# A selective-scan kernel on one core: side work for the next pass, cut into pieces and spread over 128 steps

## The chip, the cores and the metric

One Trainium2 chip, of which the kernel uses one core. The metric is the device time of one execution in microseconds; lower is better.

## What is computed

The layer takes `x` (16 sequences of 256 positions, 256 channels) and a condition, and returns a tensor of the same shape. Cut to what matters:

```python
def _ssm(h, in_w, xproj_w, dt_bias, A_log, Dskip, out_w):
    xz = h @ in_w                      # 256 -> 1024
    xs, z = jnp.split(xz, 2, axis=-1)
    xs = jax.nn.silu(xs)
    proj = xs @ xproj_w                # 512 -> 512 + 64 + 64
    dt = jax.nn.softplus(proj[..., :D_INNER] + dt_bias)
    Bm = proj[..., D_INNER:D_INNER + D_STATE]
    Cm = proj[..., D_INNER + D_STATE:]
    A = -jnp.exp(A_log)
    def step(hst, ins):
        dt_t, B_t, C_t, x_t = ins
        dA = jnp.exp(dt_t[:, :, None] * A)
        hst = hst * dA + (dt_t * x_t)[:, :, None] * B_t[:, None, :]
        y_t = jnp.einsum('bds,bs->bd', hst, C_t)
        return (hst, y_t)
    ...
    return y * jax.nn.silu(z) @ out_w
h, gate = _adaln(x, c, adaln_mamba_w, adaln_mamba_b)
h_fwd = _ssm(h, ...)
h_bwd = jnp.flip(_ssm(jnp.flip(h, 1), ...), 1)
x = x + gate * (h_fwd + h_bwd)
h, gate = _adaln(x, c, adaln_mlp_w, adaln_mlp_b)
return x + gate * (jax.nn.silu(h @ mlp_w1) * (h @ mlp_w2) @ mlp_w3)
```

Everything is float32.

## The kernel before

The main phase makes 16 passes: 8 pairs of sequences, each forward and backward. A pass has 8 chunks of 32 positions with 16 steps each, so 128 steps, numbered 0 to 127 here. One step scans 16 channels of one pair over 32 positions: one VectorE scan of 128 x 1024 elements (L866) with `dA` (the decay, from ScalarE) and `u` (the inputs, from TensorE in PSUM).

Per step, each engine does this, in this order in its own queue, then takes the next piece of side work:

- TensorE (`step`): four products that inject `u` for step j (L1008), between them two products that make the exponents for step j+2 in a PSUM bank (L1021), then four that add up outputs `y` of the half chunk before (L1040). It waits until scan j-2 has ended.
- ScalarE (`one_pass`): `put_carry` writes the carried state into `u` (L793), `decay` makes the exponentials of step j+2, a small one for the carry (L774) and a large one (L775) for each of two halves; at steps that are multiples of 8 it also copies `y` out (L786). Steps 0 to 15 of a pass have no carry.
- GpSimd, per pair of steps: it spreads dt (L525) and u (L534) over the diagonals that TensorE multiplies with, makes two carry inputs (L561, L566), and at fixed places the C weights (L547) and the first inputs of the next chunk (L553).
- SyncE issues all transfers, and holds its queue until what a transfer needs is there.

The side work is the unit of the next pass: sixteen jobs of xz (8 blocks of 128 channels, 4 of xs and 4 of z, times 2 sequences; two products each), eight of dt and two of bc (four products each, in two halves), five of transposes (`turn_inputs` 0 to 3, `turn_b`), and in even passes the normalised next input with two transposes (`turn_x`). ScalarE takes each result out of its bank (`take_xz`, `take_dt`, `take_bc`, `take_ut`, `take_bt`) and applies tanh, exp or ln; GpSimd multiplies by the sigmoid (`times_sigmoid`) and finishes the softplus in three pieces and u in a fourth (`softplus`). Each engine's `unit` is a generator, and `yield` stands for one step: `next(side, None)` at a step's end runs it up to the next `yield`. GpSimd starts it at step 4.

Three PSUM banks turn between exponents and jobs. `share_banks` deals them by a table of the slots: at each step two exponent products of the step after next take the bank that comes free first, then a job takes one for as many steps as the table says.

```python
                if slot + 2 < PASSES * JP:
                    give(("e", 2 * (slot + 2) + h), slot + 0.9 + 0.25 * h)
            ...
                    if slots:
                        give(("job", n), slot + slots + 0.2)
```

A product waits in `free_bank` for whoever held the bank before it: for `exp_done` of an earlier exponential, or for `freed` of an earlier job. In before, blocks of xz stand at steps 0, 3, 6 and so on to 45, dt at 48, 51, 60, 63, 72, 75, 84, 87 (second half in the next step), bc at 54 and 57. The tanh of the sigmoid and the ln of the softplus are in different function tables of ScalarE; `preload_act_table_set` loads one.

Of the kernel before, what the change touches and what calls it, by code (L numbers as in the profile page):

```python
# [6 lines left out]
ALU = mybir.AluOpType  # L7
# [51 lines left out]
def main_phase(nc, x, cond, w_mod, b_mod, w_in, w_xp, dt_bias, a_log, mod, scr):  # L59
# [4 lines left out]
    with ctx:  # L64
# [49 lines left out]
        pre = sb("b_pre", [P, T])  # L114
# [3 lines left out]
        nd = sb("b_nd", [P, T])  # L118
# [58 lines left out]
        clamped = sem("b_clamped")  # L177
# [36 lines left out]
        def job_slots(q):  # L214

            base, at = first_job(q), {}
            for i in range(SILUS):
                for b in range(CB):
                    at[6 * i + 3 * b] = (base + 2 * i + b, 1)
            for j in range(JB):  # L220
                for b in range(CB):
                    at[DT_SLOT[j] + 3 * b] = (base + DT_JOB[j] + b, 2)
                at[UT_SLOT[j]] = (base + UT_JOB[j], 1)
            for b in range(CB):
                at[BC_SLOT + 3 * b] = (base + BC_JOB + b, 2)
# [56 lines left out]
        with nc.Block() as block:  # L282
            @block.sync
            def _(sp):
# [10 lines left out]
                def unit(q):  # L295
# [56 lines left out]
                    put_ut(3)  # L352
                    yield
# [92 lines left out]
            def _(pool):  # L446
# [26 lines left out]
                def softplus(q, j):  # L473
# [9 lines left out]
                    pool.wait_ge(sz_stored[j], (q + 1) * 16)  # L483
                    nc.gpsimd.tensor_tensor(sd[:, j, :], pre[:, :], nd[:, :], ALU.add).then_inc(dt_made, 1)
# [1017 lines left out]
```

## Time and profile before

| | |
|---|---|
| median of 3 runs | 5379.84 us (5379.78 to 5382.82) |
| profiled execution, its own time | 5380.16 us |
| span of its trace, first to last instruction | 5378.4 us |
| busy | TensorE 91%, VectorE 88%, GpSimd 70%, ScalarE 63% |

Busy shares are means over the whole span, which has three parts: a prologue until the first scan, the 2048 scans, and the output phase. An idle time before an instruction is given as [idle <-who ended it]. Scans that follow each other undisturbed overlap by 0.08 us in the rows (each lasts 2.26, the starts are 2.18 apart), so a scan that comes late by x shows an idle time of x less 0.08.

### The profile page before, as it was taken

The page shows a single profiled execution, that of the slowest core. Times are in us where ns is not written, and L with a number is a line of the kernel's source. Part 1 is how long each engine was busy: PE and PEld are TensorE (multiplying, and loading weights), DVE is VectorE, ACT ScalarE, POOL GpSimd, SP SyncE. Part 2 cuts the span into 40 slices and gives each one's busy share as a digit, 9 for nine tenths or more (in the row PEclk, how much of TensorE's full clock was granted, in tenths as well). Part 3 has the DMA queues.
Part 4 walks back from the last instruction along what each step waited for, and adds up shares of the span by engine and source line. Part 5 has one row for each costly group of instructions (what it writes and reads, how often), then busy time and mean ns, then how long its engine had stood idle before and what let it go on. Part 6 is the DMA issues. An engine that isn't in the chain of part 4 may idle for free. (4 is left out here: it accounts for less than half of the span.)

```text
span 5378.4 us, 130410 instructions
## 1 busy us (share of the span) xinstructions
PE 4902.5 (91%) x44784; PEld 2509.1 (47%) x44784; DVE 4725.0 (88%) x2419; ACT 3391.5 (63%) x11482; POOL 3758.3 (70%) x6613
## 2 busy tenths in 40 slices
PE   6999999898989999898999999898999999886898
PEld 4544444454544444454544444454544444443444
DVE  2989899999999998999989899999999999997443
ACT  4767667676767666676767667676767667563111
POOL 4777777777787877787777777777777877775211
PEclk8999999999999999999999999999999999998999
DMA  3111111111111111111111112111111111112452
GB/s 105 51 49 51 59 37 61 41 51 52 52 51 49 59 37 60 41 51 49 53 50 50 54 39 64 41 51 49 53 50 46 59 37 43 35 27 93 153 158 66
DMA packets 433144, 306.74 MB, mean 57 GB/s; under 512 B 215921, under 2 KB 336241, under 8 KB 432497
## 3 DMA queue, kind: packets, MB, share of 16 engines
q1 hardware_dynamic: 428272, 294.39, 18.1%
q8 instruction: 349, 5.72, 0.4%
q10 hardware_dynamic: 4224, 4.19, 0.2%
q14 instruction: 299, 2.44, 0.1%
HBM read 187.27 MB, written 111.15 MB: 55 GB/s over the span
## 5 line engine op out<-in xcount | busy, mean ns | idle before, releaser
L866 DVE TENSOR_TENSOR_SCAN b_hs<-b_dA,b_u 128x1024 f32<-128x1024 f32 x2048 | 4538.7, 2271 | 291.5 <-ACT b_u L793 207.4
L1021 PE MATMUL b_ex<-b_dd,b_aw 32*128 32x512 f32 x8192 | 2688.8, 648 | 50.2 <-ACT b_dA L775 21.8
L1008 PE MATMUL b_u<-b_ud,b_bw 32*128 32x256 f32 x16384 | 2354.9, 403 | 318.0 <-DVE b_hs L866 300.8
L775 ACT ACTIVATE b_dA<-b_ex 128x496 f32<-128x496 f32 x4096 | 2294.8, 590 | 156.6 <-PE b_ex L1021 152.4
L1008 PEld LDWEIGHTS b_u<-b_ud,b_bw 32*128 32x128 f32 x16384 | 1448.9, 186 | 1197.2 <-issue 689.8
L1040 PE MATMUL b_y<-b_hs,b_cw 128*32 128x256 f32 x16384 | 1320.9, 393 | 2.3 <-DVE b_hs L866 2.3
L525 POOL TENSOR_TENSOR b_dd<-b_dr,b_mask 128x512 f32<-128x512 f32 x1024 | 1074.9, 1050 | 224.5 <-DVE b_hs L866 209.6
L793 ACT ACTIVATE b_u<-b_hin 128x32 f32<-128x32 f32 x1792 | 365.7, 204 | 1300.4 <-PE b_u L1008 1056.7
L534 POOL TENSOR_TENSOR b_ud<-b_ur,b_mask 128x512 f32<-128x512 f32 x1024 | 1085.4, 1060 | 0.1
L561 POOL TENSOR_TENSOR b_hm<-b_first,b_hs 128x32 f32<-128x32 f32 x1792 | 483.6, 270 | 573.7 <-ACT b_first L774 550.7
L1021 PEld LDWEIGHTS b_ex<-b_dd,b_aw 32*128 32x128 f32 x8192 | 834.9, 185 | 90.5 <-ACT b_dA L775 52.9
L1040 PEld LDWEIGHTS b_y<-b_hs,b_cw 128*32 128x32 f32 x16384 | 325.1, 108 | 991.4 <-issue 990.3
L774 ACT ACTIVATE b_first<-b_ex 128x16 f32<-128x16 f32 x3584 | 645.6, 180 | 27.4 <-PE b_ex L1021 24.2
L566 POOL TENSOR_TENSOR b_hin<-b_hm,b_u 128x32 f32<-128x32 f32 x1792 | 452.4, 252 | 140.5
L927 PE MATMUL b_ex<-b_xs,b_wxp 128*128 128x256 f32 x1256 | 353.8, 406 | 0.0
L919 PE MATMUL b_ex<-b_hT,b_win 128*128 128x256 f32 x1008 | 286.3, 408 | 3.1 <-ACT b_hT L619 3.1
L1176 POOL TENSOR_TENSOR c_gs<-c_gs,c_sz 128x512 f32<-128x512 f32 x64 | 79.0, 1278 | 296.4 <-DVE c_gs L1382 296.4
L927 PEld LDWEIGHTS b_ex<-b_xs,b_wxp 128*128 128x128 f32 x1256 | 214.8, 190 | 140.9 <-issue 102.1
L477 POOL TENSOR_TENSOR b_nd<-b_wy,b_ey 128x512 f32<-128x512 f32 x64 | 81.4, 1273 | 248.8 <-ACT b_wy L669 248.8
L919 PEld LDWEIGHTS b_ex<-b_hT,b_win 128*128 128x128 f32 x1008 | 173.9, 191 | 117.4 <-issue 103.0
L553 POOL TENSOR_TENSOR b_u<-b_u,b_b 128x256 f32<-128x256 f32 x224 | 138.0, 616 | 7.5 <-DMA b_u<-scratch_ut 7.2
L786 ACT ACTIVATE b_ysb<-b_y 128x128 f32<-128x128 f32 x512 | 119.8, 305 | 6.3 <-PE b_y L1040 6.3
(106 smaller groups left out, 2217.9 us busy)
## 6 DMA issues: line engine op xcount, KB each, us to landing
b_u<-scratch_ut SPq DMA_DIRECT2D x256, 128.0 KB, 2.9
scratch_y<-b_ysb SPq DMA_DIRECT2D x128, 256.0 KB, 2.3
scratch_xs<-b_xs SPq DMA_DIRECT2D x64, 256.0 KB, 2.1
scratch_sz<-b_sd SPq DMA_DIRECT2D x64, 256.0 KB, 2.2
scratch_dt<-b_sd SPq DMA_DIRECT2D x64, 256.0 KB, 2.0
scratch_ut<-b_uT SPq DMA_DIRECT2D x64, 256.0 KB, 2.3
b_ur<-scratch_ut SPq DMA_DIRECT2D x1024, 16.0 KB
b_dr<-scratch_dt SPq DMA_DIRECT2D x1024, 16.0 KB, 1.7
```

Of the source, the lines that this page charges most:

```text
L525: nc.gpsimd.tensor_tensor(dd[:, (p * PAIRS + i) % NDD, :, :], dr[:, c % 2, v:v + 1, :].broadcast_to((P, TT, TC)), mask[:, :].unsqueeze(2). ...
L534: nc.gpsimd.tensor_tensor(ud[:, i % NPR, :, :, :], ur[:, c % 2, :, v * TT:(v + 1) * TT].unsqueeze(3).broadcast_to(shape), mask[:, :].unsqu ...
L561: nc.gpsimd.tensor_tensor(hm[:, j % NM, :, :].rearrange("p h d -> p (h d)"), e0[:, j % NM, :, :].rearrange("p h d -> p (h d)"), hs[:, v, : ...
L566: nc.gpsimd.tensor_tensor(hin[:, j % NM, :, :], hm[:, j % NM, :, :], u0[:, c % 2, 2 * kp:2 * kp + 2, v, :], ALU.add).then_inc(hin_made, 1)
L774: nc.scalar.activation(e0[:, j % NM, h, :], src[:, :, 0], ACT.Exp).then_inc(e0_done, 1)
L775: nc.scalar.activation(dA[:, j % NDA, h, :, 1:TC], src[:, :, 1:TC], ACT.Exp).then_inc(exp_done, 1)
L866: nc.vector.tensor_tensor_scan(hs[:, v, :, :, kp].rearrange("p d t -> p (d t)"), dA[:, j % NDA, :, :, :].rearrange("p h d t -> p (h d t)") ...
L919: last = nc.tensor.matmul(job_bank(n)[:, 0:SEQ], win[:, k, i * P:(i + 1) * P], hT[:, q % DIRS, k, b * SEQ:(b + 1) * SEQ], start=(k == 0), ...
L927: ins = nc.tensor.matmul(job_bank(n)[:, 0:SEQ], wxp[:, k, cols], xs[:, k, b * SEQ:(b + 1) * SEQ], start=(k == 0), stop=(k == JB - 1))
L1008: ins = nc.tensor.matmul(dst[:, :, tb, :], bw[row(r), c % 2, tb, :], ud[row(r), j // 2 % NPR, tb, :, :], start=(tb == 0), stop=(tb == NTB ...
L1021: nc.tensor.matmul(e[bank_of[what]][:, :], aw[row(r), p % DIRS, v, :, :].rearrange("p b s -> p (b s)"), dd[row(r), (p * PAIRS + j // 2) % ...
L1040: ins = nc.tensor.matmul(y[q * QR:(q + 1) * QR, cols], cw[:, n, q, g * QR:(g + 1) * QR], hs[:, f * (SPN // 2):(f + 1) * (SPN // 2), :, q * ...
```

## The change

The order of the side work, its steps, and what follows from that in buffers and waits:

- z block 0 stays behind the xs blocks; z blocks 1 to 3 come behind the dt blocks. Pieces stand two or three steps apart. A dt job spans three steps, a bc job four, with the second half in the last.
- dt blocks start every 16 steps from step 25. In a dt block on ScalarE, the second `take_dt`, the exponential, the Identity, Ln and the last Identity are in five successive steps but for one step between Identity and Ln.
- The ln table is loaded behind the second half of the first dt block; the tanh table is loaded again ahead of z block 1 (`preload_act_table_set` three times a unit instead of two).
- `pre` gets two buffers, `nd` goes: GpSimd writes over `ey` and `ln`. `take_dt` waits for GpSimd's second piece of the block before, not the third. `sd` of blocks 1 to 3 carries dt first and z later, with the waits turned round.
- Normalising the next input moves from successive steps 104 to 107 of even passes to 64, 66, 80, 82; its statistics from 64 to 78 to 32 to 46.
- SyncE's order follows.

```diff
-        DT_JOB = (16, 20, 24, 27)
-        UT_JOB = (22, 26, 29, 30)
-        BC_JOB, BT_JOB, UNIT_JOBS = 18, 23, 31
-        DT_SLOT = (48, 60, 72, 84)
-        UT_SLOT = (66, 78, 90, 101)
-        BC_SLOT, BT_SLOT = 54, 69
-        TURN_SLOT = (110, 114)
...
+        XZ_SLOT = ((0, 2), (5, 7), (10, 12), (15, 17), (20, 22), (89, 92), (100, 102), (105, 107))
+        DT_SLOT = (25, 41, 57, 73)
+        BC_SLOT, BC_SPAN = (35, 51), 4
+        DT_SPAN = 3
+        UT_SLOT = (67, 83, 86, 97)
+        BT_SLOT = 70
+        TURN_SLOT = (112, 116)
...
-                    at[DT_SLOT[j] + 3 * b] = (base + DT_JOB[j] + b, 2)
+                    at[DT_SLOT[j] + 5 * b] = (base + DT_JOB[j] + b, DT_SPAN)
...
                     put_ut(3)
+                    put_sz(1)
+                    put_sz(2)
+                    if q + 1 < PASSES:
+                        hold(sp, sp_passed, full, base + UNIT_JOBS)
+                        load_win(q + 1)
+                    put_sz(3)
                     yield
...
-                    nc.gpsimd.tensor_tensor(nd[:, :], wy[:, :], ey[:, :], ALU.subtract).then_inc(nd_made, 1)
+                    nc.gpsimd.tensor_tensor(ey[:, :], wy[:, :], ey[:, :], ALU.subtract).then_inc(nd_made, 1)
                     yield from wait_steps(2)
                     pool.wait_ge(nd_made, 2 * m + 1)
-                    nc.gpsimd.tensor_tensor(nd[:, :], ln[:, :], nd[:, :], ALU.subtract).then_inc(nd_made, 1)
+                    nc.gpsimd.tensor_tensor(ln[:, :], ln[:, :], ey[:, :], ALU.subtract).then_inc(nd_made, 1)
...
-                    nc.gpsimd.tensor_tensor(sd[:, j, :], pre[:, :], nd[:, :], ALU.add).then_inc(dt_made, 1)
+                    nc.gpsimd.tensor_tensor(sd[:, j, :], pre[:, m % 2, :], ln[:, :], ALU.add).then_inc(dt_made, 1)
...
                     if m:
-                        act.wait_ge(dt_made, m)
-                    nc.scalar.activation(pre[:, cols], job_bank(n)[:, 0:SEQ], ACT.Relu, bias=bias)
+                        act.wait_ge(nd_made, 2 * m)
+                    if m >= 2:
+                        act.wait_ge(dt_made, m - 1)
+                    nc.scalar.activation(pre[:, m % 2, cols], job_bank(n)[:, 0:SEQ], ACT.Relu, bias=bias)
...
                     act.wait_ge(bent, 2 * m + 2)
+                    if m:
+                        act.wait_ge(dt_made, m)
                     nc.scalar.activation(ln[:, :], wy[:, :], ACT.Ln)
+                    yield
                     nc.scalar.activation(wy[:, :], wy[:, :], ACT.Identity, bias=less[:, :]).then_inc(logged, 1)
...
                     for j in range(JB):
+                        yield from wait_steps(2)
+                        take_dt(q, j, 0)
+                        yield from wait_steps(5)
+                        take_dt(q, j, 1)
+                        if j == 0:
+                            nc.scalar.preload_act_table_set("natural_log_exp_and_others")
+                        logs = log_part(q, j)
...
+                    nc.scalar.preload_act_table_set("exp_and_others")
+                    take_xz(q, JB + 1, 0)
+                    yield from wait_steps(3)
+                    take_xz(q, JB + 1, 1)
...
                         if k == 1:
-                            yield
+                            yield from wait_steps(gap)
...
+                        yield from project_dt(q, j, 0)
+                        yield from wait_steps(3)
+                        yield from project_dt(q, j, 1)
+                        yield from wait_steps(3)
+                        if j < CB:
+                            yield from project_bc(q, j)
```

How it moves the instructions. In these rows a product of the side work stands behind the sums (`b_y<-b_hs`) of its step; `b_ex0` to `b_ex2` are the three banks.

TensorE before, steps 48 to 50 of the first pass (first half of a dt job, second half in the next step, then a step without):

```order
L927 MATMUL b_ex1<-b_xs,b_wxp 128x256
L1008 MATMUL b_u<-b_ud,b_bw 128x16x16 [waits b_scanned]
L1008 MATMUL b_u<-b_ud,b_bw 128x16x16
L1021 MATMUL b_ex2<-b_dd,b_aw 128x512 [waits b_exp_done]
L1008 MATMUL b_u<-b_ud,b_bw 128x16x16 x2
L1021 MATMUL b_ex0<-b_dd,b_aw 128x512 [waits b_exp_done]
L1040 MATMUL b_y<-b_hs,b_cw 32x256 [waits b_y_read,b_scanned,b_cw_made]
L1040 MATMUL b_y<-b_hs,b_cw 32x256 x3
L927 MATMUL b_ex1<-b_xs,b_wxp 128x256 x2
```

TensorE after, steps 26 and 27 (the first half stood in step 25):

```order
L1043 MATMUL b_u<-b_ud,b_bw 128x16x16
L1056 MATMUL b_ex1<-b_dd,b_aw 128x512 [waits b_exp_done]
L1043 MATMUL b_u<-b_ud,b_bw 128x16x16 x2
L1056 MATMUL b_ex2<-b_dd,b_aw 128x512 [waits b_exp_done]
L1075 MATMUL b_y<-b_hs,b_cw 32x256 x4
L1043 MATMUL b_u<-b_ud,b_bw 128x16x16 [waits b_scanned]
L1043 MATMUL b_u<-b_ud,b_bw 128x16x16
L1056 MATMUL b_ex1<-b_dd,b_aw 128x512 [waits b_exp_done]
L1043 MATMUL b_u<-b_ud,b_bw 128x16x16 x2
L1056 MATMUL b_ex2<-b_dd,b_aw 128x512 [waits b_exp_done]
L1075 MATMUL b_y<-b_hs,b_cw 32x256 x4
L952 MATMUL b_ex0<-b_xs,b_wxp 128x256 x2
```

The second half now has a whole step between it and the first, and the job keeps its bank (`b_ex0`) meanwhile, so that the exponent products of steps 26 to 28 have `b_ex1` and `b_ex2` alone.

ScalarE before, step 48 (a multiple of 8: y is copied, then the ln table loaded):

```order
L774 ACTIVATE b_first<-b_ex0 128x16
L775 ACTIVATE b_dA<-b_ex0 128x16x31
L786 ACTIVATE b_ysb<-b_y 128x4x2x16 x2
L707 ACT_TABLE_LOAD
L793 ACTIVATE b_u<-b_hin 128x32
```

ScalarE after, step 32 (y, the second half of the first dt block, the load):

```order
L799 ACTIVATE b_first<-b_ex0 128x16
L800 ACTIVATE b_dA<-b_ex0 128x16x31
L811 ACTIVATE b_ysb<-b_y 128x4x2x16 x2
L669 ACTIVATE b_pre<-b_ex1,b_dtb 128x256
L670 ACTIVATE b_ey<-b_ex1,b_dtb 128x256
L732 ACT_TABLE_LOAD
L818 ACTIVATE b_u<-b_hin 128x32
```

The load stands in the same kind of step, with two more pieces ahead of it, and ahead of the carry of the next step.

ScalarE after, step 89 (the tanh table again, then half of z block 1):

```order
L799 ACTIVATE b_first<-b_ex1 128x16
L800 ACTIVATE b_dA<-b_ex1 128x16x31
L756 ACT_TABLE_LOAD
L650 ACTIVATE b_sd<-b_ex2 128x256
L653 ACTIVATE b_th<-b_ex2 128x256
L818 ACTIVATE b_u<-b_hin 128x32
```

This load is new; before, all z blocks came ahead of the ln table.

## Rows read from the trace of the kernel before

**Rows 1.** The page, costliest groups: busy, mean ns, idle before.

```profile
L866 DVE TENSOR_TENSOR_SCAN b_hs<-b_dA,b_u 128x1024 f32<-128x1024 f32 x2048 | 4538.7, 2271 | 291.5 <-ACT b_u L793 207.4
```

**Rows 2.** Stretches (us): length, busy time per engine, clock, DMA share.

```profile
1059.95:1096.21 36.26, 34.87 (x340) 17.63 (x337) 35.54 (x16) 26.78 (x100) 29.63 (x56) 1.00 0.14 45
1132.46:1174.00 41.54, 41.54 (x365) 21.77 (x365) 36.03 (x18) 28.11 (x98) 32.34 (x58) 1.00 0.18 52
...
1551.63:1591.20 39.57, 33.90 (x332) 15.86 (x335) 35.38 (x16) 24.77 (x93) 34.44 (x64) 0.98 0.18 52
...
4650.20:4929.10 278.90, 222.81 (x2540) 113.36 (x2540) 278.89 (x129) 168.80 (x621) 192.30 (x375) 1.00 0.09 25
```

**Rows 3.** Timeline of VectorE: the first scan.

```profile
108.94 2.29 DVE L866 TENSOR_TENSOR_SCAN b_hs<-b_dA,b_u 128x1024 f32<-128x1024 f32 x1 [18.60 <-PE b_u L1008]
```

**Rows 4.** Timeline of VectorE, pass 3, from step 19.

```profile
1066.77 13.38 DVE L866 TENSOR_TENSOR_SCAN b_hs<-b_dA,b_u 128x1024 f32<-128x1024 f32 x6 [0.18 <-ACT b_u L793]
```

**Rows 5.** Timelines of TensorE, ScalarE and VectorE, pass 3, from step 75.

```profile
1203.45 1.13 PE L927 MATMUL b_ex<-b_xs,b_wxp 128*128 128x256 f32 x4
1204.51 0.48 PE L1008 MATMUL b_u<-b_ud,b_bw 32*128 32x256 f32 x2
...
1205.59 0.64 PE L1040 MATMUL b_y<-b_hs,b_cw 128*32 128x256 f32 x8
1206.16 0.48 PE L1008 MATMUL b_u<-b_ud,b_bw 32*128 32x256 f32 x2
...
1207.73 0.64 PE L1040 MATMUL b_y<-b_hs,b_cw 128*32 128x256 f32 x8
...
1205.85 0.20 ACT L793 ACTIVATE b_u<-b_hin 128x32 f32<-128x32 f32 x1 [0.39 <-PE b_u L1008]
...
1203.46 2.29 DVE L866 TENSOR_TENSOR_SCAN b_hs<-b_dA,b_u 128x1024 f32<-128x1024 f32 x1 [0.38 <-ACT b_u L793]
```

**Rows 6.** Timelines of TensorE and ScalarE, pass 3, around step 70.

```profile
1187.18 0.69 PE L1021 MATMUL b_ex<-b_dd,b_aw 32*128 32x512 f32 x1 [0.75 <-ACT b_dA L775]
...
1188.78 0.64 PE L1040 MATMUL b_y<-b_hs,b_cw 128*32 128x256 f32 x8
1189.35 0.48 PE L1008 MATMUL b_u<-b_ud,b_bw 32*128 32x256 f32 x2
...
1186.35 0.20 ACT L793 ACTIVATE b_u<-b_hin 128x32 f32<-128x32 f32 x1 [2.13 <-POOL b_hin L566]
```

**Rows 7.** Timeline of VectorE, pass 3, scan of step 59.

```profile
1161.39 4.46 DVE L866 TENSOR_TENSOR_SCAN b_hs<-b_dA,b_u 128x1024 f32<-128x1024 f32 x2 [0.93 <-ACT b_u L793]
```

**Rows 8.** Timelines of ScalarE, GpSimd, VectorE, pass 3, steps 91 to 93.

```profile
1241.24 0.74 ACT L669 ACTIVATE b_wy<-b_wy,b_less 128x512 f32<-128x512 f32 x1
...
1242.06 1.28 POOL L477 TENSOR_TENSOR b_nd<-b_wy,b_ey 128x512 f32<-128x512 f32 x1 [3.64 <-ACT b_wy L669]
...
1244.31 0.62 POOL L553 TENSOR_TENSOR b_u<-b_u,b_b 128x256 f32<-128x256 f32 x1
...
1245.35 0.25 POOL L566 TENSOR_TENSOR b_hin<-b_hm,b_u 128x32 f32<-128x32 f32 x1
...
1245.96 11.21 DVE L866 TENSOR_TENSOR_SCAN b_hs<-b_dA,b_u 128x1024 f32<-128x1024 f32 x5 [1.47 <-ACT b_u L793]
```

**Rows 9.** Timelines of ScalarE and VectorE, pass 3, step 48.

```profile
1133.05 0.47 ACT L786 ACTIVATE b_ysb<-b_y 128x128 f32<-128x128 f32 x2
1133.53 1.28 ACT L707 ACT_TABLE_LOAD   x1
1134.83 0.20 ACT L793 ACTIVATE b_u<-b_hin 128x32 f32<-128x32 f32 x1
...
1135.16 2.29 DVE L866 TENSOR_TENSOR_SCAN b_hs<-b_dA,b_u 128x1024 f32<-128x1024 f32 x1 [0.43 <-ACT b_u L793]
```

**Rows 10.** Timeline of VectorE, pass 4, scan behind the normalisations.

```profile
1577.63 11.34 DVE L866 TENSOR_TENSOR_SCAN b_hs<-b_dA,b_u 128x1024 f32<-128x1024 f32 x5 [1.43 <-ACT b_u L793]
```

**Rows 11.** Timeline of ScalarE in the prologue, second dt block.

```profile
58.87 0.47 ACT L655 ACTIVATE b_pre<-b_ex,b_dtb 128x256 f32<-128x256 f32 x1 [3.85 <-POOL b_sd L484]
```

**Rows 12.** Stretch in pass 1 behind step 69: the clock column.

```profile
582.50:589.30 6.80, 6.80 (x42) 2.68 (x39) 4.70 (x3) 3.12 (x13) 6.60 (x10) 0.50 0.13 39
```

More of the change, by code:

```diff
@@ L113, in main_phase @@
         sd = sb("b_sd", [P, JB, T])
-        pre = sb("b_pre", [P, T])
+        pre = sb("b_pre", [P, 2, T])
         ey = sb("b_ey", [P, T])
@@ L698, in unit @@
                 def unit(q):
+                    c = q // DIRS + 1
+                    norm_next = q % DIRS == 1 and q + 1 < PASSES
                     nc.scalar.preload_act_table_set("exp_and_others")
-                    for i in range(SILUS):
+                    for i in range(JB + 1):
                         take_xz(q, i, 0)
-                        yield from wait_steps(3)
+                        yield from wait_steps(2)
                         take_xz(q, i, 1)
@@ L737, in unit @@
+                        if j >= 2:
+                            take_ut(q, j - 2)
+                        yield
+                        next(logs)
+                        yield
+                        next(logs, None)
+                        yield
+                        if j < CB:
+                            take_bc(q, j)
+                        elif j == 2:
+                            take_bt(q)
                         else:
                             take_ut(q, 2)
-                            yield
@@ L740, in unit @@
-                            next(logs, None)
-                            yield from wait_steps(10)
+                        yield
+                        if norm_next and j == 1:
+                            root(c)
+                        yield from wait_steps(2)
+                    nc.scalar.preload_act_table_set("exp_and_others")
+                    take_xz(q, JB + 1, 0)
+                    yield from wait_steps(3)
+                    take_xz(q, JB + 1, 1)
+                    yield
+                    plus_one(q, JB + 1)
@@ L742, in unit @@
+                    yield from wait_steps(4)
                     take_ut(q, 3)
-                    if q % DIRS and q + 1 < PASSES:
-                        c = q // DIRS + 1
+                    for i in (JB + 2, JB + 3):
+                        yield from wait_steps(3 if i == JB + 2 else 2)
+                        take_xz(q, i, 0)
                         yield from wait_steps(2)
-                        root(c)
-                        yield from wait_steps(7)
+                        take_xz(q, i, 1)
+                        yield
+                        plus_one(q, i)
@@ L748, in unit @@
+                    yield from wait_steps(4)
+                    if norm_next:
                         for k in range(MB):
@@ L921, in project_xz, with project @@
                     last.then_inc(full, 1)
-                def project(q, n, cols, b):
+                def project(n, cols, b, gap):
                     bank_free(n)
@@ L936, in project_dt @@
                         pe.wait_ge(silu_made, q * SILUS + JB)
[L937 removed]
+                    yield from project(first_job(q) + DT_JOB[j] + b, slice(j * P, (j + 1) * P), b, DT_SPAN - 1)
                 def project_bc(q, b):
[L940 removed]
+                    yield from project(first_job(q) + BC_JOB[b], slice(DI, PW), b, BC_SPAN - 1)
                 def turn_b(q):
```

163 lines of the change are left out of this document (75 added, 88 removed).

## The prediction, made before the changed kernel ran

> **What bounds the kernel now.** I read the page first: the 2048 scans of VectorE are 4538.7 us of the 5378.4 us span, with 291.5 us of idle time before them [rows 1]. Only the last pass has no side work: 128 scans in 278.90 us, 2.18 us a step [rows 2]. The profiled execution took 5380.16 us beside a median of 5379.84; the sum is made against 5380.2. The first scan starts at 108.94 [rows 3] and the last pass at 4650.20 [rows 2], so the 15 passes with side work take 4541.3 us, 302.75 each. That is 23.9 us a pass above 278.9, 358 us in all: what a better spread can win at most, besides the prologue.
>
> Then stretches of 16 steps, 34.9 us each when undisturbed [rows 2]. In pass 3, steps 16 to 31 (xz pieces three steps apart) take 36.26; steps 48 to 63 (dt and bc) take 41.54, with TensorE busy all of it. In pass 4, which also prepares an input, steps 96 to 111 take 39.57. So the price lies in the dt blocks, and in even passes in the next input.
>
> Then the chain inside a step, from the timelines. TensorE injects for scan j once scan j-2 has ended (1204.51), ScalarE puts the carry 1.34 later (1205.85) [rows 5], and the scan follows 0.33 after its carry (1134.83 to 1135.16 [rows 9]). So TensorE may start 0.51 after the start of scan j-1 (2.18 - 1.34 - 0.33), no later. A step of its own takes 1.65 (1204.51 to 1206.16), a piece of two products 1.06 more (1203.45 to 1204.51) [rows 5]. A lone piece thus makes 2.72 against 2.18, and part of that is slack: the scans show an idle time of 0.18 behind an even step. An idle time costs 0.08 more than it shows, since undisturbed scans overlap by that, and 0.02 for a longer scan: 0.28. The six scans then take 13.38 instead of 13.18 without a visible gap, so the piece in the odd step costs 0.19 [rows 4]. Three even and two odd pieces are 1.2 of the 1.4 that steps 16 to 31 lose; 0.15 is left for step 32, whose scan, at a multiple of 8, also waits for the sums.
>
> **A second piece soon after.** Behind a delayed step the carry is at its latest. The last exponent product of the next step needs a bank that ScalarE empties: with three banks turning, that of the first exponential of the step before, 0.83 after its carry. The sums of the step at 1206.16 start at 1207.73, 1.57 later, against 1.08 in the step at 1204.51 [rows 5]. So a piece two steps behind another isn't free: the scan at 1203.46 idles 0.38, a price of 0.48.
>
> While a job holds a bank over several steps only two turn, and the product needs the second exponential. With a carry at 1186.35, the exponent product waits to 1187.18, the sums to 1188.78 and the next step to 1189.35, 3.00 after the carry [rows 6]. That step had no piece and cost nothing. With one the next step would start 4.06 after the carry, its scan at 4.06 + 1.34 + 0.33 = 5.73, where the undisturbed one comes at 0.33 + 2 x 2.19 = 4.71: a price of 1.03. The trace has it once a pass: step 58 is loaded with a bank held, and the scan behind it idles 0.93 [rows 7].
>
> **The change, step by step (us per pass above 2.18 a step).** The products are as many as before; their steps move.
> - Steps 0 to 15 have no carry, so most pieces are free. 7 and 15 stand before a multiple of 8, at 0.38 each, 0.2 for the rest: 1.0.
> - Fourteen lone pieces: 20, 30, 46, 62, 78, 92, 100 at 0.28; 25, 35, 41, 51, 57, 73, 105 at 0.19: 3.3.
> - Two behind another, bank free: 22, 102, 107 at 0.48, 17 at 0.29: 1.7.
> - Second halves of dt, two behind the first with its bank held: 27, 43, 59, 75 at 1.03: 4.1. 32, 48, 64, 80 are multiples of 8; there the held bank delays the scan of the step itself by 0.70 (the 0.15 and 0.55 more) and the piece adds 0.35: 3.2 for the last three.
> - Step 32 also has the reading of y, the second half of dt and the table load on ScalarE. TensorE's piece ends 0.9 after the scan's start, take 0.8, load 1.28 [rows 9]: the carry is put at 3.05 instead of 1.85. 0.70 + 1.20 = 1.9.
> - Second halves of bc (38, 54), three steps behind, bank held: 0.52 each, 1.0. Multiples of 8 behind a late carry (24, 40, 56, 72, 88, 104) at 0.15: 0.9.
> - The table goes back in step 89. In before, y (0.48) and a load (1.28) together cost an idle time of 0.43, 0.53 [rows 9]; a load with a half of z (0.72) is 0.24 more: 0.7.
> - The exchange with GpSimd. Now Ln and the last Identity stand in one step and GpSimd waits at once: the Identity starts at 1241.24, GpSimd subtracts at 1242.06, then spreads u, and its carry input only follows at 1245.35, so the scan at 1245.96 idles 1.47 [rows 8]. Each of the four dt blocks has such a wait, 5 us a pass by estimate. Afterwards Ln is a step earlier and GpSimd asks a step after the Identity. Its work from the Identity's end to the second carry input, 3.5 us in rows 8 and 2.9 where no first inputs are made (0.62, L553), then fits but for 0.2 in two blocks, and 0.3 around step 91: 0.7.
>
> Sum 18.5. The seven passes that prepare an input get 3.25 more: the transposes with modulation stay together (1.6 + 1.1, as now), and 0.5 for the statistics. The four normalisations in successive steps (1.43 idle before the scan at 1577.63 [rows 10]) now stand two steps apart and go free. The first pass keeps 2 us of starting up. 15 x 18.5 + 7 x 3.25 + 2 = 302 against 358: 56 us less.
>
> Prologue: the first unit runs alone. ScalarE waits 3.85 for GpSimd's third piece before the next dt block [rows 11]; with two `pre` buffers it waits for the second, 1.34 earlier, three times: 4.0. dt starts 2.8 earlier, since three z blocks are no longer ahead; they now stand behind, and SyncE's queue waits for the last before it loads: +3.3. Net -3.5, between 0 and -7.
>
> At nothing: SyncE's stores of z and the load of `win` come at steps 97 to 110, behind them the next loads, due from 112 and needed at 124, 26 us later; `win` is needed at 128. SyncE's holds for dt end at steps 42, 58, 74, 90, ahead of the loads due at 44, 60, 76, 92. With that cover gone a pass would stall by as much as a load is late.
>
> 5380.2 - 56 - 3.5 = 5321.
>
> **Two rules against it.** The carry is put 0.02 after the table load's end [rows 9], so a load costs its 1.28. The Trainium skill, "ScalarE: Activation LUTs", section "What ACT_TABLE_LOAD costs", adds 1.38 us of drain to a switch and advises doing all of one set before switching; this change goes from two loads a unit to three. By the page the two on the path would cost 2 x 15 x 1.38 = 41 us more, 5362. The clock: behind the wait of step 69 in pass 1 the granted clock was 0.50 from 582.5 to 589.3 [rows 12], its lower level. The Trainium skill, "TensorE: Matmul & The Clock Gate", section on the HAM clock gate, says that idle time lowers it, and the trace agrees. The waits of rows 8 go, and my sum for after has no such stretch.
>
> **Rivals.**
> 1. The held bank costs no more than a free one. Then 8 x 0.55 = 4.4 a pass less, 66 us: 5255. Rows 6 and 7 speak against it.
> 2. Slower: each half of dt and bc now holds a bank for three or four steps, some 30 steps a pass with two banks. Once the carry is at its latest, exponentials and exponent products wait for each other and TensorE doesn't win back its lead. If each such step lost the 0.48 of rows 5, that is 14 a pass, 216 us: 5537. It decides from 0.13 a held step (4 a pass). Against it: behind the stretched step of rows 6 the next starts within the limit.
> 3. The drain behind loads: 5362.
> 4. TensorE's second pieces eat all that GpSimd's waits give back: 5380.
>
> **Chances.** Forecast 0.67 (5290 to 5350), rival 1 0.12, rival 2 0.10, rival 3 0.05, rival 4 0.06. With these the range is 5270 to 5370. A measurement tells 0.2%, 11 us, from no change. Faster 0.86, same 0.04, slower 0.10.
>
> **What would show it.** Right: idle time before the scans falls by some 45 us; steps 48 to 63 take about 38.3 instead of 41.54; no scan idles over 1 us for GpSimd behind a dt block; the scans behind steps 27, 43, 59, 75 idle 0.9; step 32 takes 3.4; three table loads a unit, 1.28 each. Wrong: those four at 0.4 (rival 1); idle times in every step from 25 to 64 (rival 2); scans that wait for a load at the start of a pass; the first scan later than 109.

## The result, and the profile after

The changed kernel takes 5368.79 us (median of 12 runs, 5366.03 to 5373.06), the kernel before 5382.67 in the runs beside it. The ratio is 0.9976, 95% interval 0.9967 to 0.9985: faster by 0.24%, 14 us where 59 were forecast. The prediction's range, 5270 to 5370, holds the result at its upper edge, but not for a reason of the forecast, whose own bounds were 5290 to 5350. The profiled execution of after spans 5369.1 us, that of before 5378.4.

From the page, the scans of VectorE (busy, mean ns, idle before); before they had 291.5 us of idle time [rows 1]:

```profile
L891 DVE TENSOR_TENSOR_SCAN b_hs<-b_dA,b_u 128x1024 f32<-128x1024 f32 x2048 | 4540.7, 2270 | 273.9 <-ACT b_u L818 187.0
```

Only 18 us less, where the prediction asked for 45. The first scan stands at 108.24 [rows 3: 108.94], the last pass at 4633.66, so the 15 passes with side work take 4525.4 us against 4541.3. Pass 3 of after in stretches of 16 steps, and the last pass (length, busy time per engine, clock, DMA share):

```profile
1016.90:1053.59 36.69, 35.68 (x351) 18.86 (x353) 35.26 (x18) 24.96 (x60) 21.55 (x26) 1.00 0.17 48
1053.59:1091.95 38.36, 37.64 (x345) 19.02 (x343) 35.65 (x16) 26.10 (x97) 28.49 (x56) 1.00 0.15 47
1091.95:1131.48 39.53, 38.61 (x345) 19.09 (x345) 35.65 (x16) 27.22 (x95) 30.61 (x57) 1.00 0.13 38
1131.48:1170.10 38.62, 38.00 (x345) 18.90 (x345) 35.66 (x17) 25.95 (x94) 30.62 (x57) 1.00 0.13 36
1170.10:1207.96 37.86, 36.81 (x345) 18.32 (x345) 35.71 (x16) 26.38 (x96) 30.63 (x57) 1.00 0.16 47
1207.96:1245.55 37.59, 35.89 (x340) 18.00 (x339) 35.62 (x17) 28.75 (x99) 30.41 (x55) 1.00 0.26 81
1245.55:1282.16 36.61, 34.68 (x340) 17.72 (x340) 35.41 (x17) 25.25 (x94) 29.44 (x57) 1.00 0.25 81
1282.16:1317.00 34.84, 28.16 (x321) 14.54 (x322) 34.84 (x17) 21.65 (x80) 24.89 (x47) 1.00 0.13 34
4633.66:4912.52 278.86, 222.93 (x2540) 113.39 (x2540) 278.86 (x129) 168.69 (x621) 191.88 (x375) 1.00 0.09 25
```

An undisturbed stretch is 278.86 / 8 = 34.86 us. What each stretch of pass 3 loses above that, in us, with the sum of the prediction's terms for it (their steps sorted into stretches; before: the same stretches of its pass 3, two of them in rows 2):

| steps | before | forecast | after |
|---|---|---|---|
| 0–15 | 0.7 | 1.0 | 1.8 |
| 16–31 | 1.4 | 3.4 | 3.5 |
| 32–47 | 1.4 | 4.3 | 4.7 |
| 48–63 | 6.7 | 3.4 | 3.8 |
| 64–79 | 4.0 | 2.9 | 3.0 |
| 80–95 | 5.0 | 2.0 | 2.7 |
| 96–127 | 0.0 | 1.6 | 1.7 |
| sum | 19.2 | 18.5 | 21.2 |

The change moved the loss from steps 48 to 95 to steps 0 to 47, and this pass got slower: 300.10 us against 298.04. Passes that prepare an input gained from 0.2 us (pass 4, 305.06 against 305.24) to 6.2 (pass 6, 302.4 against 308.7), 17 us in passes 2 to 12 together.

**TensorE's clock hides in these differences.** In the 15 passes with side work, before has 22 stretches with a granted clock of 0.50, 99 us in all. 19 of them begin in step 69, 93 or 94, where its scans wait for GpSimd, as in rows 12. After has two, 14 us, both in step 113. Pass 3 has none in either trace, and so shows the order alone. What such a stretch costs shows in the trace of before, from scan 69 to scan 73, in pass 9 and in pass 11 (length, busy time per engine, clock, DMA share):

```profile
3005.24:3017.19 11.95, 11.45 (x81) 5.36 (x82) 9.15 (x4) 5.97 (x25) 11.37 (x19) 0.71 0.14 45
3609.61:3618.83 9.22, 8.50 (x81) 4.09 (x81) 8.95 (x4) 5.97 (x25) 8.91 (x15) 1.00 0.17 57
```

The same instructions take 2.7 us longer where the mean clock is 0.71. From such comparisons of passes, the lower clock cost before some 30 us and after some 5, an estimate. That is more than the 14 us won: by it the new order alone is slower, as pass 3 is. The runs of the kernel before point the same way: their time goes with their mean clock, from 5366.46 us at 0.984 to 5393.56 at 0.978.

The steps that the prediction priced. Timeline of VectorE in pass 3 of after, steps 25 to 38 (start, length, count of scans, idle before the first of them):

```profile
1082.25 6.64 DVE L891 TENSOR_TENSOR_SCAN b_hs<-b_dA,b_u 128x1024 f32<-128x1024 f32 x3 [0.93 <-ACT b_u L818]
...
1091.95 2.29 DVE L891 TENSOR_TENSOR_SCAN b_hs<-b_dA,b_u 128x1024 f32<-128x1024 f32 x1 [0.59 <-PE b_y L1075]
1095.38 13.37 DVE L891 TENSOR_TENSOR_SCAN b_hs<-b_dA,b_u 128x1024 f32<-128x1024 f32 x6 [1.15 <-ACT b_u L818]
1109.66 4.62 DVE L891 TENSOR_TENSOR_SCAN b_hs<-b_dA,b_u 128x1024 f32<-128x1024 f32 x2 [0.90 <-ACT b_u L818]
```

The scan behind step 27 idles 0.93, as rows 7 had it. Scan 32, at a multiple of 8, waits 0.59 for the sums. Scan 33 comes 3.43 after it (1091.95 to 1095.38), where 3.4 was forecast. But scan 39, behind the second half of bc three steps after the first, idles 0.90 too, where 0.52 was priced.

### The profile page after: what moved, and what is told of

Read it like the earlier page. It is cut to its first block and busy times, and to the rows that moved or that the text cites. A ratio compares the mean times of both kernels' runs of the same rounds, so it can differ in the third digit from the quotient of the medians.

```text
span 5369.1 us, 130492 instructions
## 1 busy us (share of the span) xinstructions
PE 4970.5 (93%) x44784; PEld 2522.5 (47%) x44784; DVE 4726.2 (88%) x2419; ACT 3415.8 (64%) x11498; POOL 3751.7 (70%) x6613
## 5 line engine op out<-in xcount | busy, mean ns | idle before, releaser
L1043 PEld LDWEIGHTS b_u<-b_ud,b_bw 32*128 32x128 f32 x16384 | 1425.9, 184 | 1119.1 <-issue 635.5
L1056 PEld LDWEIGHTS b_ex<-b_dd,b_aw 32*128 32x128 f32 x8192 | 856.6, 183 | 106.7 <-ACT b_dA L800 65.9
L1211 POOL TENSOR_TENSOR c_gs<-c_gs,c_sz 128x512 f32<-128x512 f32 x64 | 79.0, 1278 | 302.4 <-DVE c_gs L1417 302.4
L473 POOL TENSOR_TENSOR b_xs<-b_xs,b_th 128x512 f32<-128x512 f32 x64 | 82.0, 1281 | 241.6 <-ACT b_th L657 241.6
L479 POOL TENSOR_TENSOR b_ey<-b_wy,b_ey 128x512 f32<-128x512 f32 x64 | 82.4, 1287 | 168.9 <-ACT b_wy L686 168.9
```

The costliest lines, as they stand in the source:

```text
L1043: ins = nc.tensor.matmul(dst[:, :, tb, :], bw[row(r), c % 2, tb, :], ud[row(r), j // 2 % NPR, tb, :, :], start=(tb == 0), stop=(tb == NTB ...
L1056: nc.tensor.matmul(e[bank_of[what]][:, :], aw[row(r), p % DIRS, v, :, :].rearrange("p b s -> p (b s)"), dd[row(r), (p * PAIRS + j // 2) % ...
```

## The experiments

Ratios are to the kernel before, from runs on the same chip.

**1. The halves in consecutive steps again.** The first halves of dt stand one step later and those of bc two, the second halves where they were:

```diff
-        DT_SLOT = (25, 41, 57, 73)
-        BC_SLOT, BC_SPAN = (35, 51), 4
-        DT_SPAN = 3
+        DT_SLOT = (26, 42, 58, 74)
+        BC_SLOT, BC_SPAN = (37, 53), 2
+        DT_SPAN = 2
...
```

> The changed kernel, but the two halves of each dt and bc product stand in consecutive steps again (first halves at 26, 31, 42, ... and 37, 53; second halves where they were). Theory A, the spacing of the halves bought nothing: in the kernel before a consecutive pair cost 0.47 and 0.53 (scans 52, 53), in the changed one a spread pair costs 0.02 and 1.0 (steps 25, 27), so the time stays at that of the changed kernel, 5369, within 8 us, and the steps behind a dt pair lose 0.5 twice instead of 1.0 once. Theory B, the spacing is what helps: each of the ten pairs a pass loses another 0.3 to 0.5, 45 to 75 us in all, 5415 to 5445.

5312.67 us, ratio 0.9872 [0.9855, 0.9888]: 56 us less than the changed kernel. Neither theory had this: the spacing costs. Timeline of VectorE in its pass 3, steps 26 and 27:

```profile
1067.97 2.29 DVE L891 TENSOR_TENSOR_SCAN b_hs<-b_dA,b_u 128x1024 f32<-128x1024 f32 x1 [0.18 <-ACT b_u L818]
1070.69 4.46 DVE L891 TENSOR_TENSOR_SCAN b_hs<-b_dA,b_u 128x1024 f32<-128x1024 f32 x2 [0.43 <-ACT b_u L818]
```

Where the changed kernel idles 0.93 behind step 27, the pair idles 0.18 and 0.43. From scan to scan that is 0.26 and 0.53 above 2.18, against 0.03 and 1.01. The steps ahead of 32, 48, 64 and 80 give something back too, since the bank is no longer held there without a product. Over 15 passes and ten pairs the 56 us are 0.37 a pair.

**2. A bank held with nothing else changed.** Same instructions in the same order; only the plan of the banks reserves the first xz piece's bank for two more steps:

```diff
-                    at[XZ_SLOT[i][b]] = (base + XZ_JOB[i] + b, 1)
+                    at[XZ_SLOT[i][b]] = (base + XZ_JOB[i] + b, 1 if b else 3)
```

> The changed kernel, but the plan of the banks keeps the bank of each first xz piece of a pair reserved for two more steps; the instructions and their order stay as they are. Theory A, a held bank is what raises a second piece from 0.48 to 1.03: the second pieces at steps 22, 102 and 107 go from 0.46 to about 1.0, that at 17 from 0.28 to 0.8, 2 us a pass and with 92 up to 2.5, so 5399 to 5407. Theory B, the second half of dt is dear for another reason (what ScalarE takes there, or its products): steps 22, 102 and 107 stay at 0.46 and the time at 5369.

5472.93 us, ratio 1.0167 [1.0150, 1.0184]: 104 us more, for eight holds a pass 0.87 each. Timelines of VectorE in pass 5, scans 22 to 24, first of the changed kernel, then of this one (its scans 23 and 24):

```profile
1672.41 2.26 DVE L891 TENSOR_TENSOR_SCAN b_hs<-b_dA,b_u 128x1024 f32<-128x1024 f32 x1
1675.06 9.02 DVE L891 TENSOR_TENSOR_SCAN b_hs<-b_dA,b_u 128x1024 f32<-128x1024 f32 x4 [0.38 <-ACT b_u L818]
```

```profile
1707.29 2.29 DVE L891 TENSOR_TENSOR_SCAN b_hs<-b_dA,b_u 128x1024 f32<-128x1024 f32 x1 [0.93 <-ACT b_u L818]
1709.92 2.29 DVE L891 TENSOR_TENSOR_SCAN b_hs<-b_dA,b_u 128x1024 f32<-128x1024 f32 x1 [0.35 <-PE b_y L1075]
```

Idle time before scan 23 goes from 0.38 to 0.93: the mechanism that the prediction took from [rows 6, 7]. What nobody priced is that the scans around it pay too (0.35 before scan 24, where the changed kernel's four scans run through; steps 2, 7 and 12 lose 0.3 to 0.5 more each), hence 104 us and not 38.

**3. Two table loads a unit instead of three.** After step 89 the table is already that of Tanh and Exp:

```diff
-                    nc.scalar.preload_act_table_set("exp_and_others")
+                    if not q:
+                        nc.scalar.preload_act_table_set("exp_and_others")
```

> The changed kernel without the table load of step 0 in every unit but the first; the table is the one loaded in step 89 of the pass before. Theory A: the load (1.28) and the reading of y (0.5) in step 0 make the exponentials late, TensorE waits for a bank in step 1 and meets the piece of step 2 without its lead, which is the 0.68 behind step 2. Without the load that falls to below 0.1: 0.6 a pass, 9 us, 5360. Theory B, the piece two steps behind the first is the cause: 0.68 stays, 5369. Theory C, each switch also drains ScalarE (1.38 more than the load's 1.28): also the idle time of ScalarE in step 0 shrinks by more than 1.28.

5357.60, ratio 0.9956 [0.9939, 0.9973]: 11 us less, theory A. The 0.68 behind step 2 is 0.14. ScalarE in step 0 of the changed kernel, and TensorE behind it:

```profile
1017.60 1.28 ACT L718 ACT_TABLE_LOAD   x1
1018.89 0.39 ACT L650 ACTIVATE b_xs<-b_ex 128x256 f32<-128x256 f32 x1
1019.17 0.38 ACT L653 ACTIVATE b_th<-b_ex 128x256 f32<-128x256 f32 x1
1019.44 1.07 ACT L800 ACTIVATE b_dA<-b_ex 128x496 f32<-128x496 f32 x2
1020.82 1.06 ACT L800 ACTIVATE b_dA<-b_ex 128x496 f32<-128x496 f32 x2 [0.32 <-PE b_ex L1056]
```

```profile
1020.08 1.12 PE L1056 MATMUL b_ex<-b_dd,b_aw 32*128 32x512 f32 x3
1021.13 0.64 PE L1075 MATMUL b_y<-b_hs,b_cw 128*32 128x256 f32 x8
1021.70 0.48 PE L944 MATMUL b_ex<-b_hT,b_win 128*128 128x256 f32 x1
```

No drain shows: xz starts 0.01 behind the load. The exponentials come at 1019.44 behind load and xz, TensorE's exponent products wait for their banks until after 1020, and the piece of step 2 starts at 1021.70 without a lead. "Steps 0 to 15 have no carry" was true, but the banks still pass through ScalarE.

**4. The load of step 32 ahead of Ln.** By the count of steps that is step 36, one later than the expectation says.

> The changed kernel, but the table load of step 32 stands in step 35, ahead of the Ln that needs it, and so away from the reading of y and the second half of dt. Theory A, the three together are the 1.25 at step 32: step 32 falls to about 0.35 and the load in step 35, beside a first half of bc, costs 0.2 to 0.5 there, net 0.4 to 0.7 a pass, 6 to 10 us, 5359 to 5363. Theory B, a table load costs its 1.28 wherever it stands: no net change, 5369.

5364.60, ratio 0.9974 [0.9961, 0.9986], the changed kernel within the error. Theory B: the 15 passes take 4525.0 us against 4525.4, and the trace is shorter because its first scan stands at 105.95. Timelines of VectorE and ScalarE of this run, steps 31 to 37:

```profile
1090.90 9.02 DVE L891 TENSOR_TENSOR_SCAN b_hs<-b_dA,b_u 128x1024 f32<-128x1024 f32 x4 [0.23 <-ACT b_u L818]
1100.78 2.29 DVE L891 TENSOR_TENSOR_SCAN b_hs<-b_dA,b_u 128x1024 f32<-128x1024 f32 x1 [0.87 <-ACT b_u L818]
```

```profile
1098.64 1.28 ACT L741 ACT_TABLE_LOAD   x1
1099.93 0.63 ACT L684 ACTIVATE b_ln<-b_wy 128x512 f32<-128x512 f32 x1
1100.47 0.18 ACT L818 ACTIVATE b_u<-b_hin 128x32 f32<-128x32 f32 x1
```

The 1.15 of scan 33 is 0.23, and load and Ln stand ahead of the carry of scan 37, which idles 0.87. No drain is seen: Ln starts 0.01 after the load. The Trainium skill, "ScalarE: Activation LUTs", section "What ACT_TABLE_LOAD costs", adds 1.38 us of it to a switch; by the rows here a load costs its 1.28.

**5. GpSimd's part alone, in the kernel before.** Two buffers `pre`, `nd` gone, and GpSimd a step later; all products stand where they stood:

```diff
                     times_sigmoid(q, SILUS - 1)
-                    yield from wait_steps(3)
+                    yield from wait_steps(4)
...
```

> The kernel before, with one part of the change alone: GpSimd asks for ScalarE's last Identity of a dt block one step later, with two buffers pre and without nd, as in the changed kernel; every product stays where it was. Theory A, GpSimd's waits were worth what the traces of before and after show (4.4 us a pass of scans held by GpSimd in odd passes, 5.9 in even ones, against 1.8 and 1.6 after): 3 us a pass less, 45 us, 5335 against the 5379 of the kernel before, about as much as the whole change should have won. The changed kernel gave it back by the spacing of its halves. Theory B, those waits only hid other ones (TensorE's, behind the same steps): under 15 us, 5365 or more.

5282.32, ratio 0.9822 [0.9805, 0.9838]: 100 us less (87 to 105 by the interval), seven times the gain of the whole change and twice what theory A gave it. The waits of GpSimd in passes 1 to 14 (engine, line, released by: us in total, times, longest), of before, of after and of this run:

```profile
POOL b_nd L477 <- ACT b_wy L669: 218.7, 56, 4.7
```

```profile
POOL b_ey L479 <- ACT b_wy L686: 146.0, 56, 2.7
```

```profile
POOL b_ey L476 <- ACT b_wy L672: 63.3, 56, 1.6
```

Mean waits of 3.9, 2.6 and 1.1 us. In pass 3, where neither trace has the lower clock, a pass is 5.1 us shorter (292.93 against 298.04), and the five scans that GpSimd held there (57, 69, 81, 85, 93) had lost 4.8. Over passes 1 to 14 the mean is 6.5: this run has no stretch of 0.50 clock in steps 69, 93 and 94, and four from step 107 on, 17 us in all. So theory A's mechanism holds with a higher price, and by the estimate above about a quarter of the 100 us is clock. Where rows 8 idle 1.47, seven scans run through, and GpSimd still waits 0.95 in step 92, with time to spare:

```profile
1205.34 15.53 DVE L869 TENSOR_TENSOR_SCAN b_hs<-b_dA,b_u 128x1024 f32<-128x1024 f32 x7 [0.23 <-ACT b_u L796]
```

```profile
1211.91 1.27 POOL L476 TENSOR_TENSOR b_ey<-b_wy,b_ey 128x512 f32<-128x512 f32 x1 [0.95 <-ACT b_wy L672]
```

**6. The normalisations two steps apart, in the kernel before.** `normalise(c, t)` is followed by two steps instead of one, the transposes stand at 113 and 117.

> The kernel before, with its four normalisations of the next input two steps apart instead of in successive steps, and the transposes behind them three steps later. Theory A: the scans 106 to 108 of the seven passes that prepare an input lose 1.7 us together today (0.41, 0.84 and 0.46), and lose nothing then: 12 us less, 5367. Rival: the waits only move with them to the steps two apart; 5379 within 5.

5375.65, ratio 0.9984 [0.9975, 0.9994], some 9 us less. That time alone lies within the rival's 5379 ± 5; the traces speak for most of theory A. Scans 105 to 110 of a pass that prepares an input lose 1.1 us instead of 2.4 and the transposes behind them 0.3 less (2.6 against 2.9 in pass 10), some 10 us over seven passes. Scans 107 and 109 still idle 0.34 and 0.56.

**7. What had helped so far, together, and the loads in free steps** (29 instead of 32, 88 instead of 89), in the changed kernel.

> The changed kernel with consecutive halves and without the table load of step 0 (the two runs above), and the other two loads in steps in which TensorE has no piece: 29 instead of 32, 88 instead of 89. From the two runs: 5313 less 11. A load in a step of its own by the rows costs 0.3 to 0.5 instead of 1.3 (step 32 with y and a half of dt) and 0.85 (step 89 with a piece): another 1.2 a pass, 18 us, and 2 in the prologue: 5283. Rival, a load costs about 1 wherever it stands, as in step 35 of the run before: 5302.

5287.17, ratio 0.9826 [0.9810, 0.9842]. The load of step 29 costs nothing: four scans from 1062.35 on run through it.

```profile
1062.35 8.82 DVE L895 TENSOR_TENSOR_SCAN b_hs<-b_dA,b_u 128x1024 f32<-128x1024 f32 x4 [0.43 <-ACT b_u L822]
...
1074.20 2.29 DVE L895 TENSOR_TENSOR_SCAN b_hs<-b_dA,b_u 128x1024 f32<-128x1024 f32 x1 [0.23 <-ACT b_u L822]
```

That of step 88 costs 0.2. Some of it went back to GpSimd: the scans 91 and 93 lose 0.9 instead of 0.26.

**8. Both halves in one step, no bank held** (`DT_SPAN = 1`, in the step of the second half).

> The changed kernel with both halves of each dt and bc product in one step (that of the second half), so that no bank is held over a step. Theory A (a held bank and TensorE's limit of 0.51 behind the scan): four products are 2.12 us in one step against a slack of 0.53 and a lead of 0.25, so each of the ten costs 1.34; against 1.03 spread and 0.8 consecutive, and the steps before a multiple of 8 lose the 0.35 behind them: 5390 to 5420. Theory B, only the held bank is dear: each costs 0.8 or less, 5313 or less.

5362.97, ratio 0.9963 [0.9950, 0.9975], between the theories. Four products in a step cost 1.07 to 1.13, not 1.34, the 0.35 behind multiples of 8 are gone, and step 32 takes 4.2:

```profile
1082.77 4.46 DVE L891 TENSOR_TENSOR_SCAN b_hs<-b_dA,b_u 128x1024 f32<-128x1024 f32 x2 [0.99 <-ACT b_u L818]
```

So a pair costs 1.1 in one step, 0.8 in consecutive steps and 1.05 or more apart.

**9. GpSimd a step later for the blocks of z behind dt, in the changed kernel.**

> The changed kernel, but GpSimd multiplies the three blocks of z that now stand behind dt one step later. In the changed kernel GpSimd waits 0.41 there for ScalarE's plus_one of the same step and its carry input follows too late: the scans 95 and 105 idle, and 96 behind the first. Theory A, as in the run with GpSimd's asking moved in the kernel before: scans 95, 96 and 105 win back 0.43, 0.15 and 0.29, 0.9 a pass, 13 us, 5356. Theory B, the wait is short (0.41 against 3.64 in the kernel before) and another one stands behind it: under 4 us, 5365 or more.

5350.36, ratio 0.9944 [0.9928, 0.9961]: 18 us less. GpSimd and VectorE in the changed kernel, steps 93 to 95:

```profile
1239.98 1.29 POOL L473 TENSOR_TENSOR b_sd<-b_sd,b_th 128x512 f32<-128x512 f32 x1 [0.41 <-ACT b_th L657]
```

```profile
1243.21 4.62 DVE L891 TENSOR_TENSOR_SCAN b_hs<-b_dA,b_u 128x1024 f32<-128x1024 f32 x2 [0.36 <-ACT b_u L818]
```

A wait of 0.41 was enough. Scans 95, 96 and 105 lose nothing now, 0.9 a pass. Passes 0 and 4 gained 3.5 and 3.2: the stretches of 0.50 clock that after has there are gone, which makes the sum larger than the 13 expected.

**10. The kernel before with experiments 5 and 6, its dt part a step later and the table load in step 47.**

> The order of the kernel before with what the runs showed to pay: GpSimd asks a step later (5282 alone), the normalisations two apart (7 to 12 us less), all of the dt part one step later so that no second half stands in the step ahead of a multiple of 8 (scans 64 and 88 lose 0.66 each there, 56 another 0.73; 0.8 a pass less, 12 us), and the table load in step 47, away from the reading of y in step 48 (0.3 a pass, 5 us). Together 5255, range 5245 to 5270. Rival: with the dt part a step later GpSimd's long pieces stand in odd steps and meet the first inputs, and its waits come back: 5290 or more.

5312.05, ratio 0.9872 [0.9856, 0.9889]: a miss by 57 us. GpSimd waits for something new, a transfer:

```profile
1251.59 0.61 POOL L552 TENSOR_TENSOR b_u<-b_u,b_b 128x256 f32<-128x256 f32 x1 [4.84 <-DMA b_u<-scratch_ut]
```

```profile
1253.12 4.46 DVE L872 TENSOR_TENSOR_SCAN b_hs<-b_dA,b_u 128x1024 f32<-128x1024 f32 x2 [1.68 <-ACT b_u L799]
```

SyncE's queue in this run, from step 97 of pass 3:

```profile
1230.79 0.34 SPq L310 DMA_DIRECT2D scratch_dt<-b_sd  x1
...
1247.33 0.59 SPq L386 DMA_DIRECT2D b_u<-scratch_ut  x1
...
1250.59 0.52 SPq L315 DMA_DIRECT2D scratch_ut<-b_uT  x1
```

SyncE holds for GpSimd's third piece of the last dt block, which it stores in step 97 instead of 96, and the loads of the next chunk stand right behind that hold. The next expectation names the last transposed block instead, but its store (L315) stands behind these loads. Scan 107 loses 1.6 a pass by it, and behind it 12 of the 15 passes have a stretch of 0.50 clock, 58 us. Together scans 105 to 112 lose 39 us more than in experiment 12. Leaving the multiples of 8 did not pay: scans 47 to 96 lose 11.2 a pass, against 10.8 in experiment 5.

**11. The halves of dt two apart, in the order of before** (experiment 5 with `DT_SLOT = (47, 59, 71, 83)` and a bank held for three steps).

> The kernel before with GpSimd asking a step later (5282), and with the two halves of each dt product two steps apart as in the changed kernel; bc stays in consecutive steps. Theory A, the spacing itself costs, in this order too: the second halves go from 0.5 to 1.0 with the bank held over one more step, and each first half now stands one step behind the second of the pair before: 0.3 to 0.6 for each of the eight, 36 to 70 us more, 5318 to 5352. Theory B, the spacing cost only because of what the changed kernel has around it: 5282 within 10.

5347.44, ratio 0.9937 [0.9921, 0.9954]: 65 us more than experiment 5, theory A at the upper end. It includes the first halves that now stand one step behind another piece, so it doesn't price the gap alone. Timeline of VectorE behind its step 52:

```profile
1134.00 4.46 DVE L869 TENSOR_TENSOR_SCAN b_hs<-b_dA,b_u 128x1024 f32<-128x1024 f32 x2 [0.93 <-ACT b_u L796]
```

**12. The best version: experiment 10 without the shift of the dt part.**

> The kernel before with GpSimd asking a step later (5282 alone), the normalisations two apart (7 to 12 us less) and the table load in step 47, ahead of the reading of y in step 48 (in the run with the dt part shifted the 0.51 behind step 48 was gone: 0.3 to 0.5 a pass, 5 to 8 us); the dt part and its transposes stand where they stood before, so the last transposed block leaves its bank in step 101 and not in 102. Expected 5266, range 5258 to 5275. If the 1.9 a pass that scan 107 lost in the run with the dt part shifted comes from SyncE's queue, whose next loads stand behind that block, it is gone here; if it comes from the load of the table or the normalisations, it stays: 5293.

5269.28, ratio 0.9795 [0.9779, 0.9811], as expected, the fastest of all and 100 us below the changed kernel. Scan 107 loses 0.2 a pass instead of 1.6. That rules out the load of the table and the normalisations, and agrees with SyncE's queue; as the whole dt part was moved back, it doesn't test one hold alone. Nearly all of the gain over experiment 5 lies in the passes that prepare an input (pass 4: 298.10 against 299.81). Moving the load won nothing: the idle time of 0.43 [rows 9] became 0.17, and the scan behind it now idles 0.65.

```profile
1105.70 2.29 DVE L871 TENSOR_TENSOR_SCAN b_hs<-b_dA,b_u 128x1024 f32<-128x1024 f32 x1 [0.17 <-ACT b_u L798]
1108.64 2.29 DVE L871 TENSOR_TENSOR_SCAN b_hs<-b_dA,b_u 128x1024 f32<-128x1024 f32 x1 [0.65 <-ACT b_u L798]
```

## Why the prediction was wrong, step by step

The direction came out as forecast and the size did not: 14 us instead of 59. The direction was in part luck: where the clock is the same in both traces, in pass 3, the changed kernel is 2.1 us slower.

**What failed is the sum for after: 18.5 a pass, where 21.2 were measured.** Over 15 passes the 2.7 are 41 us, most of the miss of 48. The terms, as the prediction put them:
- "Steps 0 to 15 have no carry, so most pieces are free: 1.0". Measured 1.8. Of the difference 0.54 is the load of step 0 (experiment 3), which the prediction never put anywhere; step 7 is 0.56 instead of 0.38.
- "Second halves of bc, three steps behind, bank held: 0.52 each". Measured 0.99 and 0.98: the third step of distance gave nothing back. Another 0.9 a pass.
- "The exchange with GpSimd: 0.7". GpSimd holds the scans 71, 75, 87, 93, 95 and 105. The losses of 75 and 93 have their price in other terms (the second half, the lone piece of step 92). The rest, with scan 96 behind one, is 1.5 in pass 3 and 1.2 in most others: 0.5 to 0.8 more. Most of it is z, whose plus_one and product now share a step with carries (experiment 9: 0.9 a pass).
- The pieces of steps 20 and 78 cost 0.64 and 0.47 instead of 0.28 each, and step 89 0.85 instead of 0.7. In most other passes step 20 is 0.26.
- Against these, the first halves at 25, 41, 57 and 73 cost 0.02 each instead of 0.19.

**What held.** Second halves of dt at 1.03: 1.01 behind 27, 43 and 59; 75 splits it over two scans. Step 32: 3.43 for 3.4, though its 0.9, 0.8 and 1.28 add up to 2.98 and not to the 3.05 used. Steps 48 to 63: 38.62 for 38.3. The boundaries: 0.70 and 0.34. The passes that prepare an input cost 2.1 to 3.0 more than the others (pass 4, with its stretch of lower clock, 4.9); 3.25 were given.

**A right number from the wrong row.** Rows 7 were read as a second piece with a bank held. But scan 57, two steps earlier, had been held by GpSimd, and in experiment 5, with the same products and banks and without that wait, scan 59 idles 0.43 and not 0.93. Timelines of VectorE: scan 57 of before, then scan 59 of experiment 5.

```profile
1155.99 4.46 DVE L866 TENSOR_TENSOR_SCAN b_hs<-b_dA,b_u 128x1024 f32<-128x1024 f32 x2 [0.52 <-ACT b_u L793]
```

```profile
1133.89 4.46 DVE L869 TENSOR_TENSOR_SCAN b_hs<-b_dA,b_u 128x1024 f32<-128x1024 f32 x2 [0.43 <-ACT b_u L796]
```

So it is luck that rows 7 agreed with the 1.03 worked out from rows 5 and 6; experiment 2 shows what a held bank costs in the changed kernel.

**What was never asked.** The prediction priced each step of after, and took before as one total. So it didn't see that its own 1.03 for a spread pair won nothing against the same pair before, 0.47 and 0.54 behind steps 51 and 52, and lost against 0.26 and 0.53 for a pair with room around it. With that the change parts into one large gain and one large loss: GpSimd −100 us, clock included (experiment 5), normalisations −9 (6), against +56 for the spacing (1), +11 for the load of step 0 (3), about +14 for where the other two stand (7 against 1 and 3), and +18 for z (9). That adds to −10 beside the −14 measured; they were measured in different surroundings and need not add exactly. The prediction's 4.3 a pass for GpSimd (5.0 to 0.7) was 5.1 in experiment 5 at an equal clock, 6.8 over all 15 passes. It had seen that the lower clock would go, but its total for before had no term for it, so that the gain could not be told from that of the order.

**The prologue.** The first scan is 0.7 earlier, −3.5 was forecast. ScalarE's wait before a dt block fell from 3.85 [rows 11] to 2.51, the 1.34 of the prediction:

```profile
55.12 0.47 ACT L669 ACTIVATE b_pre<-b_y,b_dtb 128x256 f32<-128x256 f32 x1 [2.51 <-POOL b_ln L482]
```

In experiment 5 the first scan stands at 105.99, 2.95 earlier. So the part was right, and the z blocks behind dt take it back. GpSimd ends the last dt block's work at 79.2 instead of 86.0, 6.8 earlier, as the prediction's 4.0 and 2.8 have it. But its last z ends at 88.8, and the loads for the first scan start at 89.56 instead of 90.17: the z blocks cost 6.1 and not 3.3. The output phase, the same in both kernels, took 449.4 us in the trace of before and 456.6 in that of after; over all 14 traces it lies between 449.4 and 460.2. That spread isn't the change, and hides 7 us of it when two single traces are compared.

**The rivals.** Rival 1 (a held bank is free) is refuted by experiment 2. Rival 4 (TensorE's second pieces eat what GpSimd's waits give back) is nearest to what happened, but for 14 us: it was given 0.06. Rival 2 had part of it: a hold that adds to its neighbours as well, 0.87 each in experiment 2, but not idle times in every step. Rival 3, the drain, is refuted by the rows of experiment 4. The clock: its mean over the span rose from 0.981 to 0.987 as the waits went. The Trainium skill, "TensorE: Matmul & The Clock Gate", section on the HAM clock gate, says that idle time lowers it, and the traces agree: the 19 stretches behind GpSimd's waits are gone in experiment 5.

What stays open: why a hold of three steps costs the same as one of two, and why in experiment 10 the dt part lost 0.4 a pass where 0.8 were to be won. How much of the 14 us is clock is an estimate; no run changed the clock alone.

## What to carry to other kernels

Compare stretches with the same granted clock before putting a difference down to the order of the work. Price the moved work in both kernels with the same formula before taking a difference; a term that looks small in the new order may have been smaller in the old. Where two engines exchange tiles inside a step, let the asker stand a step later: a wait of 0.41 us already cost 0.6. Spreading work over steps helps only if nothing is held in between; a bank kept over a step without work in it is a resource taken from the chain, and consecutive halves (0.8) beat both spread ones (1.05) and a single step (1.1).

## What the runs showed of the hardware

- A table load is 1.28 us everywhere, and what follows starts 0.01 to 0.02 behind it unless it waits for something else. What it costs the scans depends on the step: 0 in step 29, 0.2 in step 88, 0.54 in step 0, 0.9 to 1.0 in step 36 with Ln or step 32 with y and a half of dt.
- GpSimd's waits ahead of a carry also lowered TensorE's granted clock: 19 stretches of 0.50 behind them before, none in experiment 5. From scan 69 to 73 a pass takes 11.95 us with such a stretch and 9.22 without.
- Loads that stand behind a hold in SyncE's queue come late with it: with that hold one step of 2.2 us later, GpSimd waits 4.84 us for them.
